# Local attention: a group's loads in pieces, at most two under way, tile stores between them

### Which function is being tuned?

```python
def _L0_attn_a_ref(x, Wq, Wk, Wv, Wo, bo):
    q = (x @ Wq.T).reshape(b, l, h, dh)
    xp = jnp.pad(x, ((0, 0), (p, p), (0, 0)))          # p = 32
    k = (xp @ Wk.T).reshape(b, l + 2 * p, h, dh)
    v = (xp @ Wv.T).reshape(b, l + 2 * p, h, dh)
    win_idx = jnp.arange(l)[:, None] + jnp.arange(w)[None, :]   # w = 64
    kw, vw = k[:, win_idx], v[:, win_idx]
    scores = jnp.einsum('blhd,blwhd->blhw', q, kw) * scale
    attn = jax.nn.softmax(scores, axis=-1)
    out = jnp.einsum('blhw,blwhd->blhd', attn, vw).reshape(b, l, d)
    return out @ Wo.T + bo
...
x = x + _L0_attn_a_ref(_layernorm(x), ...)
```

### What was edited?

The loads of queries and keys for three stacked copies are split by heads into two; a group is then 11 pieces, in the order q, k, q, k, ..., values, x, values. After each issue SyncE waits until the piece before the last one has landed, so at most two of a group's pieces are under way. The stores of tiles stand between them: 3 pieces after the scores are done, the store of tile 4k+2, 5 pieces, a wait for the weighing of the values and for xb, 2 pieces, the store of tile 4k+3, the last piece.

```diff
+    QK_TURN = 16 * (1 + len(STACK_RUNS))
+    PIECES = 2 * (1 + len(STACK_RUNS)) + 3
...
+            def pieces(k, u, t):
                 batch, col = u_batch(u), u_col(u)
+                half = H // 2
+                n_q = n_k = 0
                 for n, copies, left, right in STACK_RUNS:
...
+                    for h0, heads in ((0, half), (half, half)) if copies == 3 else ((0, H),):
+                        n_q, n_k = n_q + 16, n_k + 16
+                        yield (qs[n * DH:(n + copies) * DH, k, h0:h0 + heads, :],
+                               stack_rows(qk, 0, left, copies, h0, heads, batch, col + (PAD + k * GROUP), GROUP),
+                               q_loaded[k], t * QK_TURN + n_q)
+                        yield (ks[n * DH:(n + copies) * DH, k, h0:h0 + heads, :],
+                               stack_rows(qk, 1, right, copies, h0, heads, batch, col + k * GROUP, KEYS),
+                               k_loaded[k], t * QK_TURN + n_k)
                 for odd in range(2):
...
+                    yield (vh[:, k, odd::2, :], v[batch, bass.ds(col + (k * GROUP + odd * HALF), GROUP), :]
+                           .rearrange("(w p) c -> p w c", p=P), v_loaded[k], t * 32 + (16 + 16 * odd))
+                    if odd == 0:
+                        yield xg[:, k, :, :], xv[u, k, :, :, :], x_loaded[k], t * 16 + 16
+
+            def issue(todo, n):
+
+                for _ in range(n):
+                    to, source, landed, count = todo.pop(0)
+                    sp.dma_start(to, source).then_inc(landed, 16)
+                    under_way.append((landed, count))
+                    if len(under_way) > 1:
+                        earlier, count = under_way.pop(0)
+                        sp.wait_ge(earlier, count)
+                        sp.sem_inc(passed, 1)
 
             for k in range(2):
-                load_q(k, 0)
-                load_k(k, 0)
-                load_x(k, 0)
-                load_v(k, 0)
-
-            GROUP_ITEMS = TILES * PER_TILE
+                under_way, todo = [], list(pieces(k, 0, 0))
+                issue(todo, PIECES)
 
             def turn(t, last):
...
-                for i in range(TT):
-                    k = i // TILES
-                    if i % TILES == 2 and not last:
+                def store(i):
+                    sp.wait_ge(x_out, tiles_out[i])
+                    sp.dma_start(ov[t, i // TILES, :, i % TILES, :], xo[:, i % OUT_SLOTS, :])\
+                        .then_inc(x_stored[i % OUT_SLOTS], 16)
+
+                store(0)
+                store(1)
+                for k in range(2):
+                    todo = [] if last else list(pieces(k, ahead, ahead))
+                    under_way.clear()
+                    if not last:
 
                         sp.wait_ge(scored, scores[k])
...
+                        issue(todo, 3)
+                    store(4 * k + 2)
+                    if not last:
+                        issue(todo, 5)
                         sp.wait_ge(pv_done, scores[k])
+                        sp.wait_ge(xb_ready[k], ahead)
+                        issue(todo, 2)
+                    store(4 * k + 3)
+                    if not last:
+                        issue(todo, 1)
+                        assert not todo
+                    if k == 0:
+                        store(4)
+                        store(5)
...
-            n_qk = 16 * len(STACK_RUNS)
+            n_qk = QK_TURN
```

More of the change, by code:

```diff
@@ L900, in window_stage @@
         x_stored = s.sems("x_stored", OUT_SLOTS)
+        passed = s.sem("passed")
         block = s.block()
@@ L945, in _ @@
             sp.dma_start(bo_sb[:, :], bass.AP(bo.tensor, bo.offset, [[0, P], [1, D]])).then_inc(w_loaded, 16)
-            def load_q(k, u):
+            def pieces(k, u, t):
                 batch, col = u_batch(u), u_col(u)
+                half = H // 2
+                n_q = n_k = 0
                 for n, copies, left, right in STACK_RUNS:
-                    sp.dma_start(qs[n * DH:(n + copies) * DH, k, :, :],
-                                 stack_rows(qk, 0, left, copies, 0, H, batch, col + (PAD + k * GROUP), GROUP))\
-                        .then_inc(q_loaded[k], 16)
@@ L954, in load_x @@
[L954 to L966, removed]
-                for odd in range(2):
-                    sp.dma_start(vh[:, k, odd::2, :],
-                                 v[batch, bass.ds(col + (k * GROUP + odd * HALF), GROUP), :]
-                                 .rearrange("(w p) c -> p w c", p=P)).then_inc(v_loaded[k], 16)
@@ L980, in turn @@
+            for k in range(2):
+                under_way, todo = [], list(pieces(k, 0, 0))
+                issue(todo, PIECES)
             def turn(t, last):
                 tiles_out = [sp.snap(t * TT + i + 1) for i in range(TT)]
-                group_turn = None if last else sp.snap(t + 1)
-                scores = [None if last else sp.snap(t * ITEMS + (k + 1) * GROUP_ITEMS) for k in range(2)]
+                scores = [None if last else sp.snap(t * ITEMS + (k + 1) * (TILES * PER_TILE)) for k in range(2)]
@@ L984, in turn @@
                 ahead = None if last else sp.snap(t + 1)
-                for i in range(TT):
-                    k = i // TILES
-                    if i % TILES == 2 and not last:
-                        sp.wait_ge(scored, scores[k])
[L990 to L998, removed]
-                        sp.wait_ge(pv_done, scores[k])
-                        load_v(k, ahead)
+                def store(i):
+                    sp.wait_ge(x_out, tiles_out[i])
+                    sp.dma_start(ov[t, i // TILES, :, i % TILES, :], xo[:, i % OUT_SLOTS, :])\
+                        .then_inc(x_stored[i % OUT_SLOTS], 16)
```

### What did one profiled run look like?

One profiled execution on the slowest core, in us unless ns is written; L12 is line 12 of the kernel. 1 busy time (PEld: TensorE's weight loads), 2 busy tenths in 40 slices (PEclk: granted clock), 3 DMA queues, 4 the chain that ended last, 5 costly groups with the idle time before them and its releaser, 6 DMA issues. The chain is left out here.

```text
span 2730.9 us, 55840 instructions
## 1 busy us (share of the span) xinstructions
PE 2425.3 (89%) x17253; PEld 1421.4 (52%) x17316; DVE 1752.3 (64%) x5647; ACT 1561.4 (57%) x3230; POOL 106.0 (4%) x110
## 2 busy tenths in 40 slices
PE   7678787999968499999999999999999999799998
PEld 4345454666645254444544444444444454457666
DVE  6467576222237388888888888888888887522221
ACT  3346465332324277777777777777777776433332
POOL 2300000000013000000000000000000000000000
PEclk9889898999989699999999999999999999899999
DMA  5697782411027699988988898888888898531100
GB/s 176 190 174 140 135 143 66 117 47 46 17 86 201 181 269 278 260 266 249 267 251 259 257 275 260 257 257 258 265 260 261 257 268 238 161 98 39 46 16 16
DMA packets 472944, 498.74 MB, mean 183 GB/s; under 512 B 115973, under 2 KB 432825, under 8 KB 472761
## 3 DMA queue, kind: packets, MB, share of 16 engines
q1 hardware_dynamic: 472760, 496.64, 66.1%
HBM read 276.27 MB, written 220.21 MB: 182 GB/s over the span
## 5 line engine op out<-in xcount | busy, mean ns | idle before, releaser
L1620 DVE TENSOR_REDUCE ca_top<-ca_ps 128x1 f32<-128x512 f32 (+3 forms) x896 | 501.5, 584 | 43.6 <-PE ca_ps L1801 36.5
L1736 ACT ACTIVATE ca_pt<-ca_ps 128x512 f32<-128x512 f32 (+3 forms) x896 | 430.2, 527 | 85.8 <-PE ca_ps L1832 75.9
L1801 PE MATMUL ca_ps<-ca_ks,ca_qs 96*128 96x512 bf16 (+3 forms) x1408 | 416.3, 339 | 40.9 <-DVE ca_top L1636 23.0
L1881 PE MATMUL ca_ps_o<-ca_pt,ca_vh 128*17 128x512 f32 (+3 forms) x2560 | 391.4, 547 | 1.9 <-issue 0.9
L1747 ACT ACTIVATE ca_p<-ca_p,ca_negtop 128x384 f32<-128x384 f32 (+2 forms) x512 | 309.8, 605 | 30.7 <-DVE ca_negtop L1641 29.9
L1832 PE MATMUL ca_ps<-ca_qs,ca_ks 99*128 99x512 bf16 (+3 forms) x896 | 268.0, 347 | 22.7 <-DVE ca_pt L1414 19.3
L1636 DVE CUSTOM_DVE_ANT_0 ca_p<-ca_ps,ca_bias 128x384 f32<-128x384 f32 (+2 forms) x512 | 270.6, 529 | 22.5 <-issue 22.1
L1810 PE MATMUL ca_ps<-ca_ident,ca_p 128*128 128x128 f32 x1440 | 250.5, 280 | 21.1 <-ACT ca_p L1747 11.4
L1708 ACT ACTIVATE ca_r_sb<-ca_ps 128x512 f32<-128x512 f32 x256 | 152.9, 599 | 117.0 <-PE ca_ps L1777 115.1
L1801 PEld LDWEIGHTS ca_ps<-ca_ks,ca_qs 96*128 96x128 bf16 x1408 | 133.4, 98 | 163.1 <-DVE ca_top L1636 42.0
L1708 ACT ACTIVATE ca_wt<-ca_ps 128x512 f32<-128x512 f32 x192 | 115.6, 602 | 155.4 <-PE ca_ps L1788 153.2
(11 more groups left out here) (212 smaller groups left out, 3768.9 us busy)
## 6 DMA issues: line engine op xcount, KB each, us to landing
ca_bias<-bias_rows SPq DMA_DIRECT2D x256, 384.0 KB, 4.4
prob_rows<-ca_p SPq DMA_DIRECT2D x256, 384.0 KB, 4.5
bias_rows<-ca_r_sb SPq DMA_DIRECT2D x256, 256.0 KB, 4.4
ca_w<-prob_rows SPq DMA_DIRECT2D x256, 256.0 KB, 4.0
qk_a<-pa_parts SPq DMA_DIRECT2D x32, 384.0 KB, 2.6
qk_b<-pb_parts SPq DMA_DIRECT2D x32, 384.0 KB, 2.7
wa_vh<-v_a SPq DMA_DIRECT2D x16, 544.0 KB, 14.1
wa_ks<-qk_a SPq DMA_DIRECT2D x8, 864.0 KB, 17.5
```

The lines of the kernel that those rows point to most:

```text
L1620: nc.vector.tensor_reduce(top[:, m % 2, c:c + 1], ps[:, bank, 0:far[c][1]], AX.X, ALU.max)\
L1736: nc.scalar.activation(pt[:, PT_AT[g % GPH] + b, q0:GROUP], ps[:, bank, q0:GROUP], ACT.Exp)\
L1801: nc.tensor.matmul(ps[:, bank, 0:keys], qs[0:STACK, k, i * P:(i + 1) * P], ks[0:STACK, k, k0:k0 + keys], start=True, stop=True).then_inc(b ...
L1881: done = nc.tensor.matmul(ps_o[strip * CT:strip * CT + DV, q0:GROUP], left, right[:, q0:GROUP], start=strip not in strips[:n], stop=strip ...
```

### How long did it take before?

| what | value |
|---|---|
| time, median of 3 | 2727.58 us (2727.57 to 2732.12) |
| profiled execution | 2732.72 us, span 2730.9 us |
| TensorE, VectorE, ScalarE busy | 89%, 64%, 57% of the span |
| local attention, first to last score | 147.5 to 455.7 us |
| data DMA over the span | 496.64 MB, 66.1% of 16 engines |
| instruction DMA over the span | queues of 1.21 and 0.89 MB |

### What was predicted before the run?

It took DMA as the remaining bound, 32 us a group, and expected about 34.5 us a group instead of 38.5: eight times 4 us, 32 us less, other stages unchanged. Predicted 2696 us, range 2672 to 2722.

### What happened to the run time?

Faster: a run takes 1.3% less time than it did.

The changed kernel took 2695.7 us (2693.22 to 2701.84) against 2729.85 us of the kernel before in the same comparison: a ratio of 0.9869, interval 0.9849 to 0.9888, so about 36 us faster by the ratio (34 us between the two medians).

A forecast was written before the change was run, and what follows sets the result against it.

The forecast's parts named there:

- The gaps are program loads: Local attention, TensorE: unreleased gaps, 34 us in all, are its program at the loop's jump back waiting behind queued loads.
- 20 to 30 of 34 us of gaps come off: Local attention, TensorE: with at most two pieces queued, program loads wait a few us, not eight, saving 20 to 30 us.
- Something for the clock: Local attention: some unsized extra saving, shared with the tile stores, because the clock falls in TensorE's gaps.
- Something for the tile stores: Local attention: some unsized extra saving for the tile stores, shared with the clock, on top of the gaps.
- DMA as the bound that remains, 32 us a group of 16 items: Local attention: a group moves 4.86 MB in and 0.5 MB out, at 172 GB/s 32 us a group.
- VectorE's busy 1.8 us an item: Local attention: VectorE's own work, from 40.11 us busy in a 50 us window, 1.8 us an item, 29 us a group.
- The 172 GB/s: Local attention: rate of a full DMA queue, taken from 155 GB/s at a share of 0.90.
- The sum, eight groups at 4 us less each: Local attention: about 34.5 us a group instead of 38.5, eight times 4 us, 32 us less; other stages stay.
- The way to a slower kernel, a queue that runs dry: Local attention: SyncE blocked between stores, loads take 42 us a group, 28 us more, 2756 us; slower given 0.14.

### Why was the prediction right, and where two steps were not?

The main cause: TensorE's instructions come by DMA in packets of 16 KB, and in the kernel before 10 of the 21 packets that came while a group's loads (4,864 KB) kept the data queue busy came late, so that TensorE ran out of instructions; none of the 14 that came with little data did. TensorE then stood still for want of instructions: ten stalls, 35 of the 38.4 us of idle time that nothing in the profile ends during the local attention. With at most two pieces under way it stands still for 7.0 us, and for 3.2 us more it waits for values. The kernel went from 2729.85 to 2695.7 us; with the limit alone taken away again it is back at a ratio of 0.9964 to the kernel before, against 0.9869 with it, so the limit makes about 26 of the 36 us.

- **The gaps are program loads: held.** They stand inside rows of matmuls that have no wait between them (14 of 16, then 4.5 us, then 2), most of them at the same instructions in the kernel before and in the changed one without its limit, and each ends 1.4 to 2.3 us after an instruction packet has come. With TensorE's loop written out, the kernel before loses the two gaps at the jump back, 15.6 us, under the same burst of loads (DMA share 0.97), loads two instruction packets fewer (72 instead of 74), and gets about 9 us faster, although a gap of 5.4 us comes up a little later. The prediction named the jump back alone; eight of the ten stalls, some 20 us, stood elsewhere in the program, where it only runs on.
- **20 to 30 of 34 us of gaps come off: held.** Of the three lines of waits with 34.4 us, 10.2 us are left, 24 us less, and 3.2 of these 10.2 us are the wait for values; a fourth line with 4.0 us, not counted in the prediction, went too. That is 28 us of the 37.2 us by which the time from first to last score fell.
- **Something for the clock: likely.** In the 5 us behind the two long gaps the granted clock was 0.69 and VectorE finished 6 instructions instead of 10; over the scores the mean granted clock rose from 0.91 to 0.96. The 9 us that the gaps leave unexplained fit such slow restarts, but no run separates them.
- **Something for the tile stores: wrong.** VectorE's additions waited for TensorE 32 times of 32, never for a store.
- **DMA as the bound that remains, 32 us a group of 16 items: wrong, and the number came out by accident.** A group does take about 32 us after the change, but not for its loads: VectorE works through 2.1 instructions a microsecond with a DMA share of 0.81 and with 0.15 alike, and TensorE is busy for 40.00 of 40 us. The bound is the chain of compute engines, TensorE ahead, at 2.0 us an item. The prediction took VectorE's busy 1.8 us an item for its floor and left out what the other engines take. The 172 GB/s that it took for a full queue were no limit either: the changed kernel moved 173 GB/s with a DMA share of 0.81. The sum, eight groups at 4 us less each, was near in size (32 us; first to last score fell by 37.2) because the gaps and their restarts make that difference.
- **The way to a slower kernel, a queue that runs dry: real, one step further.** With one piece under way instead of two a group took 53 us and the kernel 2841.24 us. A piece of queries or keys alone needs 4.5 to 4.7 us from issue to landing, be it 256, 384 or 432 KB. With two under way TensorE waits for a load once behind the first, the 3.2 us for values.

### What carries over to other kernels?

Here an idle engine with no releaser, inside a row of instructions that have no wait between them, was short of instructions: look at the instruction queues in the same microseconds and at what fills the data queue. The label alone is not enough, as one of the three waits without a releaser in the changed kernel was a wait for values. Loads that are needed only later should be issued in pieces with a bound on what is under way, at least two of them: one at a time left DMA idle here, with a share of 0.43. Before a DMA share is called a bound, compare the rate of the engines in a stretch with much DMA and in one with little.

### What did the runs show of the hardware?

TensorE's program arrives in packets of 16 KB: 1.21 MB in 74 packets in the kernel before. The Trainium skill, page "Advanced Engine Details and Errata", section "ISA Cache", gives a line of 16 KB or 256 instructions; the packets agree in size. With a jump back over the loop of 32 items the kernel loads two packets that the kernel without the jump doesn't have, and the jump itself took 6.79 us in the kernel before and 5.31 us in the changed one, against a median of 0.15 us.

Such a packet is held up by data on another queue. In these traces the hold-up was shorter where less was queued: the same pair of places at the jump back cost 7.4 and 8.2 us before, 6.5 and 2.7 us with the pieces but no limit, 5.3 and 1.5 us with two pieces under way. The Trainium skill, page "DMA: Bandwidth & Descriptors", section "Queues, rings and completion order", has each DMA engine take turns between the rows that have work, a packet at a time; by that rule alone the depth of the other row would matter little. No run here shows one engine's turns. The 33.6 us of gaps without the limit against 7.0 us with it show that a bound on what is queued helps; whether by the depth of the queue or because it is full for shorter stretches, no run separates.
